# Two causal attentions of 16 narrow heads: one head at a time with parts staged through DRAM, or four heads at once in lanes of 32 rows

## What was changed

The narrow attention is written anew. Queries and keys of four heads are made by one projection with the weights spread into lanes of 32 rows, one lane to a head; a lane holds a head's parts in fp16 (scaled by a power of two that a small new phase, `narrow_scales`, works out from the weights), and nothing goes to DRAM. A list of slots is planned ahead: one slot has a step of maxima for four heads (one block of 128 queries against up to 512 keys), a step of scores, exponentials and contexts for four heads (one block of 128 keys against up to 512 queries), and one side task on a bank of its own. The matmuls of a pair of heads go to different rows of TensorE and different banks; VectorE reduces and ScalarE exponentiates a pair of banks with one instruction. Variant b scores with two such products, and takes the maxima of the first alone. The layer norm handles variance, root and inverse by chunks of 512 tokens instead of all at once and spreads the inverse with two fp16 matmuls in place of an fp32 one; some table loads of ScalarE are triggered earlier. The loads at the start are ordered anew, and the block-diagonal matrix J and the repeated scales come laid out from the host. Of the diff, the removed body of the old attention (printed above), `narrow_scales` and the side tasks are left out.

```diff
-                pe.wait_ge(inverted.sem, inverted.base + 1)
+                    mm.then_inc(var_in.sem, 1)
+
                 for c in range(CH):
+                    pe.wait_ge(inverted.sem, inverted.base + 3 * (c + 1))
                     for t in range(CH * c, CH * (c + 1)):
-                        mm = nc.tensor.matmul(ps[:, c, (t % CH) * P:(t % CH + 1) * P], rs[:, t:t + 1].broadcast_to([P, P]),
-                                              w["ident"][:, :], start=True, stop=True)
+                        at = slice((t % CH) * P, (t % CH + 1) * P)
+                        nc.tensor.matmul(ps[:, c, at], rh[:, t:t + 1].broadcast_to([P, P]), w["identh"][:, :],
+                                         start=True, stop=False)
+                        mm = nc.tensor.matmul(ps[:, c, at], rl[:, t:t + 1].broadcast_to([P, P]), w["identh"][:, :],
+                                              start=False, stop=True)
                     mm.then_inc(spread.sem, 1)
...
+                nc.scalar.activation(spare[:, :], w["eps"][:, 0:1], ACT.Sqrt)
                 for c in range(CH):
                     act.wait_ge(centred.sem, centred.base + c + 1)
                     nc.scalar.activation(sq[:, chunk(c)], xc[:, chunk(c)], ACT.Square).then_inc(squared.sem, 1)
...
+                    act.wait_ge(var_in.sem, var_in.base + c + 1)
+                    nc.scalar.activation(sd[:, c * CH:(c + 1) * CH], ps[:, VARB + c, c * CH:(c + 1) * CH], ACT.Sqrt,
+                                         bias=w["eps"][:, 0:1]).then_inc(rooted.sem, 1)
...
+                def finish(c):
+                    dve.wait_ge(spread.sem, spread.base + c + 1)
+                    nc.vector.scalar_tensor_tensor(dst[:, chunk(c)], xc[:, chunk(c)], 1.0 / ROOT_UNIT, ps[:, c, :],
+                                                   ALU.mult, ALU.mult)
...
+                    tiles = slice(c * CH, (c + 1) * CH)
+                    done = inverted.base + 3 * c
+                    dve.wait_ge(rooted.sem, rooted.base + c + 1)
+                    nc.vector.reciprocal(rs[:, tiles], sd[:, tiles]).then_inc(inverted.sem, 1)
+                    dve.wait_ge(inverted.sem, done + 1)
+                    nc.vector.tensor_scalar(rh[:, tiles], rs[:, tiles], ROOT_UNIT, None, ALU.mult).then_inc(inverted.sem, 1)
+                    dve.wait_ge(inverted.sem, done + 2)
+                    nc.vector.scalar_tensor_tensor(rl[:, tiles], rs[:, tiles], ROOT_UNIT, rh[:, tiles], ALU.mult,
+                                                   ALU.subtract).then_inc(inverted.sem, 1)
+                    if c >= 2:
+                        finish(c - 2)
+                finish(CH - 2)
...
+def narrow_plan(kind):
+
+
+    units = [(j, c) for j in range(GROUPS) for c in (range(CH) if j % 2 == 0 else reversed(range(CH)))]
+    m_steps = [(u, i, kc) for u, (j, c) in enumerate(units) for i in range(CH) for kc in range(c + 1)]
...
+def narrow_attention(k, w, kind, work=None):
+
+
...
+                def do_build(name):
+
+                    side, j, c = name[1:]
+                    b, e = j % 2, nth(name)
+                    at, dst = stage[e % 2], main[side][:, b, chunk(c)]
+                    pool.wait_ge(took_a.sem, took_a.base + taken_like(name))
+                    if kind == "a":
+                        hc = high[:, e % 2, :]
+                        nc.gpsimd.tensor_scalar(hc, at, pattern(f"c{side}"), 1.0, ALU.mult, ALU.mult).then_inc(split.sem, 1)
+                        pool.wait_ge(split.sem, split.base + e)
+                        nc.gpsimd.tensor_tensor(dst, at, hc, ALU.subtract).then_inc(built.sem, 2)
+                    elif side == "q":
...
+                def score(n, p):
+
+                    u, j, c, t, q0, m = s_piece(n)
+                    out, b = entry(("s", 2 * n + p)), j % 2
+                    if t == 0 and p == 0:
+                        pe.wait_ge(took_v.sem, took_v.base + taken_like(("turn", u)))
+                    keys, queries = slice(t * P, (t + 1) * P), slice(q0, q0 + m)
+                    masked = t >= CH * c
+                    operands = [(main["k"], main["q"])] if kind == "a" else [(pure["k"], pure["q"]), (main["k"], main["q"])]
+                    for x, (kt, qt) in enumerate(operands):
+                        for i, l in enumerate((2 * p, 2 * p + 1)):
+                            mm = nc.tensor.matmul(out[:, i, 0:m], kt[rows(l), b, keys], qt[rows(l), b, queries],
+                                                  start=(x == 0), stop=(not masked and x == len(operands) - 1),
+                                                  tile_position=(LANE * l, 0))
+                    if masked:
+                        for i in range(2):
+                            mm = nc.tensor.matmul(out[:, i, 0:P], w["identb"][:, :], w["mask_kq"][:, :], start=False,
+                                                  stop=True)
+                    mm.then_inc(scored.sem, 1)
+
+                def maxima(n, x):
+
+                    u, j, c, tile, kc, m = m_piece(n)
+                    out, b, p = entry(("m", 2 * n + x)), j % 2, 1 - x
+                    if x == 0 and (n == 0 or m_steps[n - 1][0] != u):
+                        named = [y for y in xs if y[0] == "build" and y[2] == j and (y[3] <= c if y[1] == "k" else y[3] == c)]
+                        pe.wait_ge(built.sem, built.base + 2 * max(nth(y) for y in named))
+                    source = main if kind == "a" else pure
+                    masked = kc == c
+                    for i, l in enumerate((2 * p, 2 * p + 1)):
+                        mm = nc.tensor.matmul(out[:, i, 0:m], source["q"][rows(l), b, tile * P:(tile + 1) * P],
+                                              source["k"][rows(l), b, kc * BANK:kc * BANK + m], start=True,
+                                              stop=not masked, tile_position=(LANE * l, 0))
+                    if masked:
+                        for i in range(2):
+                            mm = nc.tensor.matmul(out[:, i, m - P:m], w["identb"][:, :], w["mask_qk"][:, :], start=False,
+                                                  stop=True)
+                    mm.then_inc(max_in.sem, 1)
+
+                def apply(n, half):
+
+                    u, j, c, t, q0, m = s_piece(n)
+                    cuts = [(0, m)] if m <= BANK // 2 else [(0, BANK // 2), (BANK // 2, m)]
+                    if half >= len(cuts):
+                        return
+                    a, z = cuts[half]
+                    if half == 0:
+                        pe.wait_ge(exped.sem, exped.base + 2 * (n + 1))
+                        if t == 0 and u >= 1:
+                            pe.wait_ge(ctx_out.sem, ctx_out.base + u)
+                        if j == 0 and t % CH == 0:
+                            pe.wait_ge(took_a.sem, took_a.base + taken_like(("v", t // CH)))
+                    at = q0 - c * BANK
+                    for l in range(LANES):
+                        head = t * H + LANES * j + l
+                        mm = nc.tensor.matmul(ps[rows(l), CTXB, at + a:at + z],
+                                              vs[:, head:head + 2, :].rearrange("p h x -> p (h x)"),
+                                              pr[:, n % PRING, l // 2, l % 2, a:z], start=(t == 0 and half == 0),
+                                              stop=False, skip_group_check=True, tile_position=(0, LANE * l))
+                    if half == len(cuts) - 1:
+                        mm.then_inc(applied.sem, 1)
+
...
+                    for n in m_now:
+                        maxima(n, 1)
+                    for n in behind[0:1]:
+                        apply(n, 1)
+                    for n in behind[1:]:
+                        apply(n, 0)
+                        apply(n, 1)
+                    for n in s_now[1:]:
+                        score(n, 0)
+                        score(n, 1)
+                    if x_now is not None:
+                        feed(x_now)
 
...
+                def exp(n, p):
+
+                    m = s_piece(n)[5]
+                    act.wait_ge(scored.sem, scored.base + 2 * n + p + 1)
+                    if n >= PRING and p == 0:
+                        act.wait_ge(applied.sem, applied.base + n - PRING + 1)
+                    nc.scalar.activation(pr[:, n % PRING, p, :, 0:m], pair(("s", 2 * n + p))[:, :, 0:m], ACT.Exp,
+                                         scale=undo).then_inc(exped.sem, 1)
+
...
+                def reduce_pair(n, x):
+
+                    u, j, c, tile, kc, m = m_piece(n)
+                    p = 1 - x
+                    dve.wait_ge(max_in.sem, max_in.base + 2 * n + x + 1)
+                    nc.vector.tensor_reduce(pmax[:, u % 2, 2 * p:2 * p + 2, tile - CH * c, kc], pair(("m", 2 * n + x))[:, :, 0:m],
+                                            AX.X, ALU.max).then_inc(max_out.sem, 1)
```

More of the change, by code:

```diff
@@ L141, in _, with layernorm @@
             sp.wait_ge(loaded.sem, loaded.base)
-def layernorm(k, w, src, dst):
+ROOT_UNIT = 128.0
```

(178 more changed lines are left out.)

870 lines of the change are left out of this document (408 added, 462 removed).

## The computation

```python
x = x + attn_a(layernorm(x))     # causal, 16 heads of width 8, 2048 tokens, width 128
x = x + butterfly_ffn(layernorm(x))
x = x + attn_b(layernorm(x))     # the same, with  scores += lambda * (tanh(Q) @ J) @ tanh(K).T
x = x + butterfly_ffn(layernorm(x))
x = x + diagonal_attn(layernorm(x))
x = x + qlora_ffn(layernorm(x))  # three blocks, each with a layernorm of its own
x = x + wide_attn(layernorm(x))  # 16 heads of width 64, not causal
x = x + qlora_ffn(layernorm(x))

def attn_a(x):
    q, k, v = split(x @ in_proj_w.T + in_proj_b)          # (S, 16, 8) each
    scores = where(j > i, -inf, q @ k.T * 8 ** -0.5)
    return softmax(scores) @ v @ out_proj_w.T + out_proj_b

def layernorm(x):
    return (x - mean(x)) / sqrt(var(x) + 1e-5)
```

## Where the time went without the edit

| what | value |
|---|---|
| time, median | 3798.43 us |
| the profiled execution: its time, its span | 3803.41 us, 3801.7 us |
| busy over the span | PE 3340.1 us (88%), DVE 2608.1 us (69%), ACT 2023.1 us (53%), POOL 1430.0 us (38%) |
| first layer norm | from 21.03 us to 39.3 us |
| first narrow attention | projections from 39.95 us, loop to 673 us, division and projection to 701 us |
| second narrow attention | tanh from 779.58 us, first exponential at 868.90 us, loop to 1427 us, end at 1455 us |
| granted TensorE clock | 0.98 of full speed in the first loop, 0.50 from 1650 to 2000 us (diagonal attention) |

### One profiled run, no edit

How to read it: one execution, slowest core, us unless ns; L and a number is a source line. 1 busy time by engine, 2 the same in 40 slices (tenths; PEclk the granted TensorE clock), 3 DMA queues, 4 the chain that set the end, 5 groups by cost and what they waited for, 6 DMA issues and landing times. The chain is left out here.

```text
span 3801.7 us, 48410 instructions
## 1 busy us (share of the span) xinstructions
PE 3340.1 (88%) x18383; PEld 1218.2 (32%) x18383; DVE 2608.1 (69%) x3841; ACT 2023.1 (53%) x2756; POOL 1430.0 (38%) x1000
## 2 busy tenths in 40 slices
PE   3999999639999987688888786999999999999987
PEld 2333333313333334111111153333333333333334
DVE  3777777357777763799999934766666666666623
ACT  1455555214555542699999731555454554555533
POOL 0144432010111110000000001888888888888870
PEclk7899999769999997555555586999999999999998
DMA  3111110031001100212111000100000000000000
GB/s 110 48 46 40 53 34 11 24 97 31 26 17 39 30 14 22 52 14 18 15 17 16 4 1 14 28 15 15 15 14 15 18 25 15 15 15 14 15 1 11
DMA packets 72084, 97.08 MB, mean 26 GB/s; under 512 B 49325, under 2 KB 51373, under 8 KB 70830
## 3 DMA queue, kind: packets, MB, share of 16 engines
q1 hardware_dynamic: 61038, 80.31, 9.1%
q0 software_dynamic: 10816, 13.68, 1.4%
HBM read 53.94 MB, written 19.01 MB: 19 GB/s over the span
## 5 line engine op out<-in xcount | busy, mean ns | idle before, releaser
L1393 POOL TENSOR_TENSOR wi_acc<-wi_acc,wi_pr 128x1024 f32<-128x1024 f32 x448 | 1054.3, 2353 | 148.8 <-ACT wi_pr L1587 102.4
L601 DVE TENSOR_REDUCE na_pmax<-ps 128x1 f32<-128x512 f32 (+2 forms) x1360 | 761.1, 606 | 250.6 <-PE ps L514 163.4
L591 ACT ACTIVATE na_pr<-ps 128x1024 f32<-128x1024 f32 (+7 forms) x768 | 591.2, 775 | 595.4 <-PE ps L480 479.5
L1642 DVE TENSOR_REDUCE wi_pmax<-ps 128x1 f32<-128x512 f32 x1024 | 658.6, 686 | 353.4 <-PE ps L1465 352.5
L1587 ACT ACTIVATE wi_pr<-ps,d_undo 128x1024 f32<-128x1024 f32 x512 | 562.3, 1113 | 591.2 <-PE ps L1423 556.1
L962 PE MATMUL ps<-di_qs,di_ks 72*128 72x512 bf16 x1024 | 528.6, 620 | 85.9 <-ACT ps L990 28.2
L973 DVE TENSOR_REDUCE di_m_head<-ps 128x1 f32<-128x1024 f32 x512 | 580.6, 1211 | 15.1 <-PE ps L962 15.1
L990 ACT ACTIVATE ps<-ps,di_m_head 128x1024 f32<-128x1024 f32 x512 | 557.1, 1091 | 21.6 <-DVE di_m_head L973 21.5
L511 PE MATMUL ps<-na_ks,na_qs 96*128 96x512 bf16 (+3 forms) x1366 | 451.4, 365 | 104.2 <-DMA na_ks<-k_parts 103.0
L1437 PE MATMUL ps<-wi_pr,wi_v 128*64 128x512 f32 x2048 | 494.4, 603 | 1.2 <-ACT wi_pr L1587 1.2
L463 POOL DMA_DIRECT2D num_den<-na_us x256 | 138.8, 575 | 932.6 <-ACT na_us L582 930.6
(11 more groups left out here) (252 smaller groups left out, 3051.2 us busy)
## 6 DMA issues: line engine op xcount, KB each, us to landing
wi_qq<-wi_high SPq DMA_DIRECT2D x32, 256.0 KB, 4.3
na_qs<-q_parts SPq DMA_DIRECT2D x54, 96.0 KB
na_ks<-k_parts SPq DMA_DIRECT2D x54, 96.0 KB
q_parts<-na_qp SPq DMA_DIRECT2D x9, 512.0 KB
k_parts<-na_kp SPq DMA_DIRECT2D x9, 512.0 KB
bf_tu<-f_up POOLq DMA_DIRECT2D x9, 512.0 KB, 4.7
bf_td<-f_down POOLq DMA_DIRECT2D x9, 512.0 KB, 5.4
di_qs<-dq_parts SPq DMA_DIRECT2D x144, 32.0 KB
```

The lines of the kernel that those rows point to most:

```text
L591: nc.scalar.activation(pr[:, n % RING, 0:m], src, ACT.Exp).then_inc(exped.sem, 1)
L601: nc.vector.tensor_reduce(pmax[:, j:j + 1], ps[:, MAXB[j % len(MAXB)], 0:m], AX.X, ALU.max).then_inc(max_out.sem, 1)
L1393: nc.gpsimd.tensor_tensor(part, so_far, pr[:, n % RING, :], ALU.add).then_inc(summed.sem, 2 if t == 1 else 1)
L1642: nc.vector.tensor_reduce(pmax[:, 2 * j + n:2 * j + n + 1], bank(e + n), AX.X, ALU.max).then_inc(took_v.sem, 1)
```

## On the chip

New time over old: 0.977, so faster.

The changed kernel takes 3709.44 us (median of four runs, 3704.84 to 3715.34) against 3798.39 us before: a ratio of 0.977, 95% interval 0.9756 to 0.9785. That is 89 us faster, where 428 us had been forecast; 3709 us lies far above the range of 3250 to 3530 us. The profiled execution's span is 3703.1 us.

What follows compares the result with a forecast made beforehand. TensorE and VectorE were taken to bound the narrow attentions together. From 3798 us, about 370 us for the attentions and 56 us for the layer norms came off, giving about 3370 us, with 3250 to 3530 us holding 8 times in 10.

Steps and rivals of the forecast that it cites:

- about 370 us: Both narrow attentions: time given back, from 661 to 465 us in a and from 675 to 500 us in b.
- 24 us a head: TensorE's share in the narrow attention after the change, by estimate, against 33 us a head before.
- That TensorE and VectorE bound the attentions: Narrow attentions before: in the first loop's 563 us TensorE is busy 529 us, VectorE 426 us, ScalarE only 304 us.
- VectorE's 370 us and ScalarE's 320 us: Work per narrow attention after: VectorE 271 us full steps, some 66 us shorter, about 35 us side tasks; ScalarE about 320.
- That the products of a pair of heads overlap: Score and maximum products on TensorE: same columns, different rows, so should overlap; without overlap, some 3530 us.
- 2.8 us for a full slot, 160 slots, 414 us at the clock of before: Loop of a narrow attention: 112 full slots at 2.8 us plus 48 short ones at 2.1 us, 414 us.
- the 0.98 of the old loop: Granted TensorE clock of the old first attention loop, which the forecast assumed the new attentions keep.
- forecasts of 465 and 500 us: Narrow attentions after: a 465 us against 661 us; b, with one more product, 500 us against 675 us.
- the forecast's two sizes: Slots of the narrow attention loop: 2.8 us for a full slot, 2.1 us for a short one.
- all-or-nothing case of 4050 us: Narrow attentions: matmuls on 32 rows draw only 1.2 GHz, kernel about 4050 us; chance of slower 0.06.
- 50 us for lead and tail: Time around the loop of narrow attention a, added to 414 us to give 465 us.
- 56 us for the layer norms: 14 layer norms: each loses the 6.22 us fp32 spreading, of which about 4 us shows once chunked.

## Looking back

### Why the prediction was wrong

**The outcome and its main cause.** The kernel became 89 us faster, where 428 us had been forecast. Between the two profiled executions the 14 layer norms gave 55 us, forecast at 56 us, and the two attentions 47 us (668 to 629 us and 690 to 682 us), forecast at about 370 us. The main cause is that TensorE, the busiest engine of the attentions before, sets their time, and the change takes too little off it. It is busy 549 of 629 us and 609 of 682 us, against 569 us in each attention before, and its granted clock fell from 0.92 to 0.81 and from 0.91 to 0.87. Even at full clock throughout, its work would by estimate be at least 549 - 239 / 2 = 429 us and 609 - 177 / 2 = 520 us (239 and 177 us being the time at 1.2 GHz), where the forecast's estimate of 24 us a head makes 384 us of 16 heads. The runs that show it: with 200 us taken off VectorE in each attention, they lost only 18 and 12 us; with 38 and 33 us of idle products put into TensorE's gaps, they became 17 and 7 us longer. Nor was a lighter TensorE a faster one: with the contexts in fp16, which spares it 1152 matmul records in each attention, the clock fell to 0.56 and 0.64 and the kernel took 3746 us, longer than with fp32 contexts.

**That TensorE and VectorE bound the attentions: half right.** TensorE does. VectorE does not, any more: with the reductions cut to a quarter of their columns VectorE worked 169 instead of 368 us in each attention, and the attentions lost only 18 and 12 us. ScalarE is no bound either: TensorE stood idle for a bank that an exponential still held for 25 us of the first attention and 9 us of the second.

**VectorE's 370 us and ScalarE's 320 us: right in size.** They measured 368 us in both, and 339 and 348 us. An exponential of two banks took 1113 ns, not the 1025 ns carried over from before; for the 224 full ones that is 20 us. But these terms were not what the time is made of.

**That the products of a pair of heads overlap: right.** Two score products and two maximum products of 512 columns ran within 0.4 us at full clock. The Trainium skill says in "TensorE: Matmul & The Clock Gate", Part 3 (packing small matmuls), that products in different row groups run concurrently, and the trace agrees with these 0.4 us.

**2.8 us for a full slot, 160 slots, 414 us at the clock of before: wrong, and this is the step that failed.** Three things were missed in it. The clock: the forecast let the attentions keep the 0.98 of the old loop, and they got 0.81 and 0.87, so that 239 and 177 us of them ran at 1.2 GHz. If TensorE worked all that time, full clock would save half of it, at most 120 us and 89 us of the 164 us and 182 us by which the attentions missed their forecasts of 465 and 500 us. The count: the sum has 160 slots, each with maxima and scores. The plan in the kernel makes 186 and 190, of which only 125 and 124 carry both; 35 and 36 have maxima and no scores, 16 have scores after the last maxima, and 10 and 14 have neither. The size: from 340 to 390 us, at a clock of 1.00, 17 steps of scores and 16 or 17 of maxima took 50 us, 2.9 us each, though only somewhat more than half of them were full, for which mix the forecast's two sizes make about 2.5 us. One full slot took 2.49 us (349.80 to 352.29 us) without its side task and 3.05 us with it. How the rest of the miss, at least 138 us of 346, divides between count and size was not tried. In the second attention TensorE's work for its second score product comes on top: 609 against 549 us busy, where the forecast gave that attention 35 us more than the first. The prediction had named the clock, but only as an all-or-nothing case of 4050 us with 6 chances in 100, and it came in part. The row that it took for this case, the diagonal attention at 0.50, is of products on 72 rows, not 32.

**50 us for lead and tail: wrong.** The stretches ahead of 100 us and behind 590 us lasted 62 + 77 us, and in the second attention those ahead of 790 us and behind 1330 us 68 + 74 us, at granted clocks of 0.65 to 0.77. The lead is a chain of fp32 projections and GpSimd operations; in the tail the last units' scores run after all maxima are done, TensorE busy 68 of 77 us, with VectorE at work for 10 us. These 139 and 142 us are not all beside the 160 slots: the first tail holds 34 of the 320 exponentials, so the miss cannot be parted cleanly between the loop and its two ends.

**What lowers the clock.** Gaps go with it, in part. In a stretch of 16 us in which scores waited for the maxima of their own unit, TensorE was busy 9.78 us and its clock was 0.59, after 1.00 in the 16 us before. With idle products in such gaps the clock rose from 0.81 to 0.86 and from 0.87 to 0.93, but they cost more than they returned (3727 us). With the plan changed so that no slot takes two steps of scores, TensorE's idle time fell from 80 to 54 us and from 73 to 50 us, the clock rose only to 0.82 and 0.89, and the kernel took 3659 us. The Trainium skill describes in "TensorE: Matmul & The Clock Gate", under "A second HAM failure mode: psum-queue depth-cycling", a kernel whose short idle times between groups of matmuls make the clock swing between its two levels; these runs agree as far as the gaps go. They are not the whole: from 608 to 624 us of the changed kernel TensorE was busy without a break at a clock of 0.50, and with fp16 contexts and added products on all 128 rows it was busy 690 of 732 us at a clock of 0.61. What else holds the clock was not settled.

**56 us for the layer norms: right in size.** From the start of the first subtraction to the end of the last product the 14 norms went from 203.0 to 147.8 us, 55.2 us less, between 1.4 and 6.5 us each. Of this 3.7 us were gained in the subtractions and the rest behind them; the spreading in fp16 was not tried apart from the root and the inverse by chunks. With the norm of before put back, the kernel took 3785 us in the median, against 3709 us. The start, said to move little, became 4.6 us longer (the first subtraction at 27.7 instead of 23.1 us). The first norm's last products, before, each after a wait (start us, us, engine):

```profile
34.47 0.69 DVE L195 TENSOR_TENSOR XN<-ln_xc,ps 128x512 f32<-128x512 f32 x1 [2.17 <-PE ps L173]
36.17 0.69 DVE L195 TENSOR_TENSOR XN<-ln_xc,ps 128x512 f32<-128x512 f32 x1 [1.02 <-PE ps L173]
37.72 0.69 DVE L195 TENSOR_TENSOR XN<-ln_xc,ps 128x512 f32<-128x512 f32 x1 [0.86 <-PE ps L173]
38.62 0.69 DVE L195 TENSOR_TENSOR XN<-ln_xc,ps 128x512 f32<-128x512 f32 x1 [0.21 <-PE ps L173]
```

and after, when the last three come closely behind one another:

```profile
35.09 0.69 DVE L202 SCALAR_TENSOR_TENSOR XN<-ln_xc,ps 128x512 f32<-128x512 f32 x1 [0.49 <-PE ps L181]
...
36.19 1.87 DVE L202 SCALAR_TENSOR_TENSOR XN<-ln_xc,ps 128x512 f32<-128x512 f32 x3
```

### What to carry to other kernels

Where the profile shows two engines near their limit, take work off both or expect little: cutting VectorE's time in each attention from 368 to 169 us was worth 18 and 12 us here, since TensorE stayed as busy as it was. Where the kernel plans its slots ahead, take their count from the plan: the sum had 160 slots with both kinds of step, the plan makes 186 and 190. When a change makes TensorE's work lighter or puts gaps into it, forecast the time at both clock levels and read the granted clock of each stretch afterwards; the busy share alone hides it. Before adding a rule such as an extra step in every sixth slot, count the slots that it leaves without work for the engine that bounds: without that rule the kernel took 3659 us instead of 3709 us.

### What the runs showed of the hardware

- Less work on TensorE can cost time: fp16 instead of fp32 contexts took the granted clock from 0.81 to 0.56 and from 0.87 to 0.64, and the kernel from 3709 to 3746 us.
- A busy TensorE is no guarantee of the full clock: it was busy 769 of 812 us in one run, at a mean clock of 0.68, and in the changed kernel 16.00 of 16 us (608 to 624 us) at a clock of 0.50.
- Four products on 32 rows each, in four row lanes and four banks, took the 0.4 us in which two of them run (349.80 to 350.20 us of the changed kernel, at full clock).
- An exponential with its scale in a column of SBUF took 1113 ns for two banks of 512; the narrow one of the kernel before, without a scale, took 1025 ns. The wide attention of the kernel before has an exponential of as many columns, laid out alike and with such a scale, and that took 1113 ns too; so the 88 ns go with the scale.
